# Attention in one fused kernel: weighing the values of two steps together, every second step

**Profiler page.** How to read it: one execution, slowest core, us unless ns; L and a number is a source line. 1 busy time by engine, 2 the same in 40 slices (tenths; PEclk the granted TensorE clock), 3 DMA queues, 4 the chain that set the end, 5 groups by cost and what they waited for, 6 DMA issues and landing times. The chain is left out here.

```text
span 2237.3 us, 40415 instructions
## 1 busy us (share of the span) xinstructions
PE 1868.0 (83%) x11148; PEld 1160.1 (52%) x11149; DVE 1309.1 (59%) x3394; ACT 819.1 (37%) x1814; POOL 353.3 (16%) x328
## 2 busy tenths in 40 slices
PE   4997987569999999999999996443299999999990
PEld 3776876314343434353535332432177777777770
DVE  4675349367877787777777881655233333333335
ACT  0442112117666666666666764221011111111110
POOL 1000111311010101010100010565311111111120
PEclk7998998559999999999999998555599999999995
DMA  3003840051322131313030300344111111111107
GB/s 106 1 0 102 243 123 0 11 96 40 58 47 52 39 58 37 61 34 64 27 70 22 70 7 3 92 127 123 56 36 36 35 39 35 35 39 36 35 26 255
DMA packets 121833, 132.95 MB, mean 59 GB/s; under 512 B 16029, under 2 KB 115753, under 8 KB 121722
## 3 DMA queue, kind: packets, MB, share of 16 engines
q1 hardware_dynamic: 100746, 102.29, 19.3%
q0 software_dynamic: 9984, 20.51, 2.7%
q10 hardware_dynamic: 10992, 9.01, 1.3%
HBM read 90.86 MB, written 40.46 MB: 59 GB/s over the span
## 5 line engine op out<-in xcount | busy, mean ns | idle before, releaser
L1140 DVE TENSOR_REDUCE half_max<-ps 128x1 f32<-128x384 f32 x1152 | 574.0, 551 | 149.2 <-PE ps L972 128.5
L972 PE MATMUL ps<-short_then_w 96*128 96x384 bf16 x1152 | 391.4, 342 | 28.3 <-DMA short_then_w<-qk_parts 18.2
L981 PE MATMUL ps<-short_then_w 99*128 99x384 bf16 x1152 | 385.6, 337 | 33.5 <-ACT short_then_w L1095 15.5
L1095 ACT ACTIVATE short_then_w<-ps 128x384 f32<-128x384 f32 x768 | 336.3, 490 | 123.0 <-PE ps L981 101.2
L981 PEld LDWEIGHTS ps<-short_then_w 99*128 99x128 bf16 x1152 | 110.8, 97 | 353.5 <-ACT short_then_w L1095 205.6
L1633 PE MATMUL ps<-short_then_w,x_hT 96*128 (+1 forms) x832 | 289.0, 489 | 0.4 <-issue 0.4
L1664 ACT ACTIVATE hidden<-ps 128x768 f32<-128x768 f32 x104 | 84.3, 811 | 480.2 <-PE ps L1633 480.2
L1685 DVE COPY hiddenT<-ps 128x768 f32<-128x768 f32 x104 | 99.6, 958 | 232.6 <-PE ps L1640 232.5
L1649 PE MATMUL ps<-gate_then_w,hiddenT 128*128 x1248 | 220.3, 326 | 0.9 <-DVE slot_out L1693 0.8
L1649 PEld LDWEIGHTS ps<-gate_then_w,hiddenT 128*128 128x128 f32 x1248 | 200.4, 190 | 1.4 <-issue 1.4
L1633 PEld LDWEIGHTS ps<-short_then_w,x_hT 96*128 96x128 f32 (+1 forms) x832 | 150.9, 191 | 85.5 <-issue 2.6
(11 more groups left out here) (196 smaller groups left out, 2387.7 us busy)
## 6 DMA issues: line engine op xcount, KB each, us to landing
short_then_w<-qk_parts SPq DMA_DIRECT2D x288, 96.0 KB, 3.8
toeplitz<-filt_rows SPq DMA_DIRECT2D x48, 512.0 KB, 5.3
qk_parts<-gate_then_w SPq DMA_DIRECT2D x24, 576.0 KB, 3.0
slot_rows<-slot_x SPq DMA_DIRECT2D x104, 96.5 KB, 1.9
expert_rows<-tok_y SPq DMA_DIRECT2D x16, 576.0 KB, 10.1
short_then_w<-in_w SPq DMA_DIRECT2D x8, 576.0 KB
gate_then_w<-in_w SPq DMA_DIRECT2D x8, 576.0 KB
out_dram<-h_resid ACTq DMA_DIRECT2D x8, 576.0 KB, 7.7
```

What stands on the lines that cost most here:

```text
L972: nc.tensor.matmul(ps[:, k % SB, 0:QH], QS[0:SPLIT, g * GH + h, i * P:(i + 1) * P], KS[0:SPLIT, g * GH + h, half * QH:(half + 1) * QH], st ...
L981: nc.tensor.matmul(ps[:, SB + c % XB, 0:QH], KS[:, g * GH + h, j * P:(j + 1) * P], QS[:, g * GH + h, half * QH:(half + 1) * QH], start=Tru ...
L1095: nc.scalar.activation(PT[M % 3][:, h, :], ps[:, SB + c % XB, 0:QH], ACT.Exp, scale=HD ** -0.5).then_inc(exp_set, 1)
L1140: nc.vector.tensor_reduce(mx[:, g, k // 2, k % 2:k % 2 + 1], ps[:, k % SB, 0:QH], AX.X, ALU.max).then_inc(mx_set, 1)
```

**Old kernel.**

| what | value |
|---|---|
| time, median of 3 | 2234.5 us (2232.51 to 2236.65) |
| span of the profiled execution | 2237.3 us |
| PE busy in the span | 1868.0 us (83%) |
| DVE busy in the span | 1309.1 us (59%) |
| ACT busy in the span | 819.1 us (37%) |
| weighing (L992), first to last start | 501.4 to 1371.7 us |
| DVE busy in 1000 to 1050 us | 42.07 of 50 us |
| ACT busy in 1000 to 1050 us | 35.55 of 50 us |

**Computes.**

```python
h = _ln(x, ln1_g, ln1_b)
qkv = (h @ qkv_w).reshape(B, S, 3, HEADS, hd).transpose(2, 0, 3, 1, 4)
q, k, v = (qkv[0], qkv[1], qkv[2])
att = jax.nn.softmax(jnp.einsum('bhqd,bhkd->bhqk', q, k) * hd ** (-0.5), axis=-1)
o = jnp.einsum('bhqk,bhkd->bhqd', att, v).transpose(0, 2, 1, 3).reshape(B, S, D)
x = x + o @ proj_w + proj_b
```

**Change tried.** The weighing is called at even steps only, and then for the two steps before. The exponentials of a step go to one of four buffers, the fourth of which is new memory; the counts on which others wait are shifted to fit.

```diff
-        PT = [PT2[:, 0], PT2[:, 1], core.GY[:, at:at + GH * QH].rearrange("p (h t) -> p h t", h=GH)]
+        PT = [PT2[:, 0], PT2[:, 1], core.GY[:, at:at + GH * QH].rearrange("p (h t) -> p h t", h=GH), sb("exp_scores", [P, GH, QH])]
+        NPT = len(PT)
...
                 def weigh_values(b, M):
+                    weigh_block(b, M)
+                    weigh_block(b, M + 1)
+
+                def weigh_block(b, M):
                     g, half, j = M // MICRO, M % MICRO // TB, M % TB
                     if M % MICRO == 0:
                         pe.wait_ge(v_full, b * NG + (g + 1))
-                    pe.wait_ge(exp_set, b * (M_ALL * GH) + ((M + 1) * GH + XB))
+                    if j % 2 == 0:
+                        pe.wait_ge(exp_set, b * (M_ALL * GH) + ((M + 2) * GH + XB))
                     if j == 0:
                         pe.wait_ge(ov_set, b * (2 * NG) + (2 * g + half + 1))
                     for h in range(GH):
-                        mm = nc.tensor.matmul(ps[32 * h:32 * h + 32, 5, 0:QH], V[:, j, g * GH + h, :], PT[M % 3][:, h, :],
+                        mm = nc.tensor.matmul(ps[32 * h:32 * h + 32, 5, 0:QH], V[:, j, g * GH + h, :], PT[M % NPT][:, h, :],
                                               start=(j == 0), stop=(j == TB - 1))
                     mm.then_inc(pv_done, 1)
...
-                            if q == 1 and M > 0:
-                                weigh_values(b, M - 1)
+                            if q == 1 and M > 0 and M % 2 == 0:
+                                weigh_values(b, M - 2)
                             if q == 1 and M == 0 and not first:
-                                weigh_values(b - 1, M_ALL - 1)
+                                weigh_values(b - 1, M_ALL - 2)
...
-                            nc.scalar.activation(PT[M % 3][:, h, :], ps[:, SB + c % XB, 0:QH], ACT.Exp, scale=HD ** -0.5).then_inc(exp_set, 1)
+                            nc.scalar.activation(PT[M % NPT][:, h, :], ps[:, SB + c % XB, 0:QH], ACT.Exp, scale=HD ** -0.5).then_inc(exp_set, 1)
```

More of the change, by code:

```diff
@@ L919, in place_values @@
                         if before is not None:
-                            pool.wait_ge(pv_done, before * M_ALL + ((g + 1) * MICRO + 3))
+                            pool.wait_ge(pv_done, before * M_ALL + ((g + 1) * MICRO + NPT))
                         nc.gpsimd.tensor_tensor(V[:, :, hs, 0:HD], VN[:, :, g * GH * HD:(g + 1) * GH * HD].rearrange("p i (h c) -> p i h c", h=GH),
@@ L1037, in _ @@
                 pe.wait_ge(w_in, 64)
-                pe.sem_inc(pv_done, 3)
+                pe.sem_inc(pv_done, NPT)
                 for j in range(JOBS):
@@ L1050, in _ @@
                 batch(B - 1, False, True)
-                weigh_values(B - 1, M_ALL - 1)
+                weigh_values(B - 1, M_ALL - 2)
                 for what in ORDER[:LATE]:
@@ L1084, in keep_sums @@
                 def keep_sums(b, g, half):
-                    act.wait_ge(pv_done, b * M_ALL + ((2 * g + half + 1) * TB + 3))
+                    act.wait_ge(pv_done, b * M_ALL + ((2 * g + half + 1) * TB + NPT))
                     nc.scalar.activation(ov[:, :], ps[:, 5, 0:QH], ACT.Copy).then_inc(ov_set, 1)
```

**Effect.** The edit cost 1.0% of the run time.

The changed kernel took 2255.18 us (median of 4, 2253.44 to 2258.4), beside 2233.51 us for the kernel before (median of 4): 1.0102 of the time before, with a 95% interval of 1.0088 to 1.0117. That is 21.7 us slower. The spans of the two profiles differ by 15.1 us only, since the profiled execution of the kernel before was a long one: 2237.3 us, beside 2227.7 to 2234.8 us in 25 timed runs of the same kernel.

A forecast was written before the change was run, and what follows sets the result against it. The prediction took the order of TensorE's stream to set the attention step. Its terms, 9 + 18 + 15 - 18 = +24 us, were taken as +18 us because copies and readings meet: 2252 us, range 2226 to 2274.

The forecast's parts named there:

- the term for the copies of sums: Ends of even steps in the attention: 48 copies at 0.49 us, less 6.2 us of weighing's waits, cost +18 us.
- terms that meet: Steps where copies of sums and readings of projections meet: the sum of +24 us was taken as +18 us.
- the readings: Ends of even steps where ScalarE reads the next batch's projections: 2.2 us per batch, seven times, cost +15 us.
- a pause that is covered once instead of twice: Undisturbed attention steps: two exponentials cover the weighing pause once per pair, +0.06 us a pair, about +9 us over 144 pairs.
- half as many switches into weighing: TensorE's 251 gaps before weighing, together 72.5 us: halving their number gives back at most 36 us, counted as -18 us.
- the rival of the prediction: Attention steps: pauses stay hidden, TensorE's stream alone bounds, 36 us of switches return, about 2199 us; chance of faster 0.25.
- The fourth buffer: Exponentials' buffers in the attention: the fourth frees nothing by itself, since waiting for a buffer does not hold these steps.

**Why the prediction was right.**

The change was forecast to cost 18 us (2252 us) and cost 21.7 us (2255.18 us). The direction and the main mechanism held. That the two sums lie so close is partly luck: the term for the copies of sums was too large, 6 us were taken off for terms that meet without a row that shows how much, and two things that the profiles show were not foreseen, shorter edges from batch to batch (-6.1 us) and a lower clock in the last batch (about +3 us).

**The main cause: ScalarE's other work had been hidden beside a weighing in each step, and half of the steps lost theirs.** In a step TensorE makes four score products for ScalarE's exponentials. Before, one weighing stood between the second and the third of them in every step; now two stand there in even steps and none in odd ones. The prediction said that what ScalarE does at the end of an even step would lie in the way of the odd step. Where ScalarE makes three readings of the next batch's projections there, the third score product of the odd step comes 1.32 us after the second, with a weighing between them or without. So the odd step stays about as long as it was (4.07 us after 4.11) and the even step, with two weighings, grows from 4.11 to 4.64 us. The three pairs of steps in which this happens lost 12.7 us in the profiles. The three that follow, whose even steps end in one copy of a projection (step 12 in a copy of sums as well), lost 3.8 us: there the odd step's wait fell from 1.21 to between 0.79 and 0.88 us, so a part of the weighing was saved. Together that is 16.5 us of the 20.1 us by which the pairs differ; 15 us had been forecast for the readings. With one weighing per step put back in steps 1 to 14 alone, the kernel took 2234.72 us beside 2232.47 us before. With the pairs kept and ScalarE's readings of three even steps moved behind the second exponential, the wait fell from 1.32 to 0.58 us and the time to 2245.62 us; the same move in the kernel before gained 3.8 us.

**The copies of sums were over-sized.** The prediction charged 48 copies with 0.49 us each and took off the 6.2 us of waiting for them: 18 us, or about 0.37 us a copy. Pairs with a copy and no reading went from 5.05 to 5.30 us, plain ones (no copy, no reading, no edge of a batch) from 5.03 to 5.00 us, so a copy costs about 0.28 us more than it did (0.25 + 0.03). Only three of six per batch stand in such pairs: 5.7 us. The others fall into steps with readings or at the edge of a batch, where their share can't be read apart.

**The plain pairs gave back less than counted.** The prediction had +9 us for a pause that is covered once instead of twice and -18 us for half as many switches into weighing: together -9 us over 144 pairs, 0.06 us off each. Measured were 0.03 us off. Two weighings behind one another took 1.43 us where twice the 0.78 us of one is 1.56 us. That saves 0.13 us a pair, or 19 us over 144 pairs by an estimate from the plain ones, near the 18 us. But from the third product of an even step to the next weighing it took 3.57 us and not the 3.52 us that the prediction added up. So the rival of the prediction, in which the pauses stay hidden and the full 36 us of switches come back, did not come true.

The Trainium skill says in "TensorEngine Tiling (Array Packing)", section "Key Properties", that a change of tiling mode drains the TensorE. The weighing uses 128x32 tiles and the score products the whole array, and the trace fits: a second weighing behind the first costs 0.65 us (1.43 less 0.78), 0.13 us less than one by itself. No run tells the change of tiles from the change of type, for the score products are bf16 and the weighing f32.

**Not foreseen, and open:** at the edges from one batch to the next the profile of the changed kernel is 6.1 us shorter. The last two weighings of a batch stand after it in the first step of the next, and one could think that a wait there swallows them. But two kernels that weigh every step had shorter edges in their profiles too, by 5.3 us with the fourth buffer alone and by 2.6 us with the readings moved, so most of the 6.1 us need not come from the pairs. The granted clock differs there. In the 15 us behind each of the five edges at which the loop over the batches goes round, it was 0.77 to 0.89 in the kernel before, and 1.00 at three of the five and 0.89 at two in the changed kernel. ScalarE's wait for the first exponentials of a batch there is no shorter: 13.4 us in five waits before and 13.3 us in five after.

**The fourth buffer** was said to free nothing; alone it made no difference that can be measured (1.0008, interval 0.9998 to 1.0017).

**What to carry to other kernels.**

A block of work on one engine that makes a second engine idle may be the very place where the second engine's other work is hidden. Before gathering such blocks, look in the steps that lose theirs for what ends the wait: if that is the second engine, the step gets hardly shorter, and the block is paid for where it goes (0.49 to 0.60 us a pair here, where a second weighing takes 0.65 us). Moving that other work to where the first engine is busy with something else takes the loss away, but it did not make the gathering pay here. With the move, the three pairs of steps took 7.32, 7.98 and 7.75 us with the weighings gathered and 7.36, 8.07 and 7.73 us without, and the whole kernel 2245.62 us beside 2228.67 us.

**What the runs showed of the hardware.**

Sixteen 128x32 products behind one another held TensorE's next full product back by 1.43 us, eight by 0.78 us. So about 0.13 us of each lone group of eight did not grow with the number of products. I had taken the time as proportional.

In the last batch of the changed kernel's profile the granted clock fell to 0.66 and 0.72 for two windows of 5 us, with 0.50, the lower of its two levels (1.2 and 2.4 GHz), in whole windows of 1 us between 1366 and 1368 us. Before that it was at 1.00, with TensorE busy 4.12 of 5 us. A double weighing then took 2.72 us instead of 1.43. Some 3 us of the difference between the two profiles are this. Whether it belongs to the change is not shown, but it may: all three profiled kernels that weigh in pairs there have such a fall in the last batch, and none of the three that weigh every step has.

The other way round at the edges where the loop over the batches goes round: with the kernels that weigh every step the clock fell behind all five, in each of three profiles, and with the pairs behind none or two. At one of these edges in the kernel before, TensorE had stood idle for 1.89 us before a product (830.25) and ran at 0.50 from 833 to 835 us; at the same edge of the changed kernel it had stood idle for 0.66 and 0.43 us (before 828.57 and 831.26), and the clock stayed at 1.00.
